# Moving the four-column sums for degree and layernorm shift from VectorE to GpSimd in a graph network kernel

**Trace summary.** One profiled execution on the slowest core, in us unless ns is written; L12 is line 12 of the kernel. 1 busy time (PEld: TensorE's weight loads), 2 busy tenths in 40 slices (PEclk: granted clock), 3 DMA queues, 4 the chain that ended last, 5 costly groups with the idle time before them and its releaser, 6 DMA issues.

```text
span 961.6 us, 17747 instructions
## 1 busy us (share of the span) xinstructions
PE 838.4 (87%) x5081; PEld 451.4 (47%) x5081; DVE 838.1 (87%) x1851; ACT 667.2 (69%) x1163; POOL 603.1 (63%) x523
## 2 busy tenths in 40 slices
PE   2699988898989999898988998889998999989993
PEld 2445444554454444454545454455445444544432
DVE  4888889999899998999889998799989999897776
ACT  0586667677786768677786777767768676876765
POOL 3346665677666777477756667467765677746655
PEclk9999999999999999999999999999999999999997
DMA  5313331134403343033321433113340223203331
GB/s 126 88 24 67 68 76 33 35 77 83 95 21 78 78 88 67 15 77 81 86 55 23 88 78 77 47 35 77 78 96 26 56 56 64 47 13 66 66 74 48
DMA packets 187777, 60.88 MB, mean 63 GB/s; under 512 B 136838, under 2 KB 187660, under 8 KB 187676
## 3 DMA queue, kind: packets, MB, share of 16 engines
q1 hardware_dynamic: 185856, 58.74, 28.0%
q10 hardware_dynamic: 1756, 0.86, 0.4%
q0 software_dynamic: 64, 0.07, 0.1%
HBM read 17.70 MB, written 8.39 MB: 27 GB/s over the span
## 4 chain that ended last, share of the span: by engine, by line
DVE 31%; PE 22%; issue 20%; ACT 18%; DMA 4%; DVEq 3%; POOL 2%; ACTq 0%; POOLq 0%; SPq 0%
DVE half L808 6%; DVE cand L836 6%; ACT r_gate L585 5%; DVE cand L825 5%; DVE agg_lo L830 4%; ACT half L569 3%; ACT z_gate L579 3%; DMA nat<-half 3%; ACT x L547 2%; DVEq L701 2%; ACT w L552 2%; PE ps_r L385 2%; PE ps_z L385 2%; PE ps_r L387 2%; PE ps_r L386 2%
## 5 line engine op out<-in xcount | busy, mean ns | idle before, releaser
L909 POOL TENSOR_TENSOR diff<-h,n_gate 128x512 f32<-128x512 f32 x160 | 207.7, 1298 | 263.2 <-ACT n_gate L619 263.2
L619 ACT ACTIVATE n_gate<-cand,miscT,unscale 128x512 f32<-128x512 f32 x160 | 130.1, 813 | 213.4 <-DVE cand L836 213.2
L914 POOL TENSOR_TENSOR diff<-diff,z_gate 128x512 f32<-128x512 f32 x160 | 236.8, 1480 | 47.2 <-ACT z_gate L579 38.6
L808 DVE SCALAR_TENSOR_TENSOR half<-h,half 128x512 f16<-128x512 f32 x160 | 150.8, 943 | 44.5 <-ACT half L569 44.0
L825 DVE SCALAR_TENSOR_TENSOR cand<-ps_hn,bias_hn,r_gate 128x512 f32<-128x512 f32 x160 | 118.7, 742 | 40.3 <-ACT r_gate L585 27.8
L585 ACT ACTIVATE r_gate<-ps_r,bias_rz,unscale 128x512 f32<-128x512 f32 x160 | 122.5, 766 | 6.7 <-PE ps_r L387 6.0
L579 ACT ACTIVATE z_gate<-ps_z,bias_rz,unscale 128x512 f32<-128x512 f32 x160 | 121.6, 760 | 1.8 <-issue 1.8
L836 DVE TENSOR_TENSOR cand<-ps_in,cand 128x512 f32<-128x512 f32 x160 | 108.8, 680 | 5.0 <-PE ps_in L387 4.8
L830 DVE SCALAR_TENSOR_TENSOR agg_lo<-ps_agg,agg_hi 128x512 f16<-128x512 f32 x160 | 108.7, 679 | 2.7 <-ACT agg_hi L591 2.0
L840 DVE TENSOR_TENSOR h<-n_gate,diff 128x512 f32<-128x512 f32 x160 | 108.9, 680 | 0.7 <-POOL diff L914 0.7
L591 ACT ACTIVATE agg_hi<-ps_agg 128x512 f16<-128x512 f32 x160 | 94.0, 587 | 9.9 <-PE ps_agg L433 9.9
(11 more groups left out here) (136 smaller groups left out, 1915.3 us busy)
## 6 DMA issues: line engine op xcount, KB each, us to landing
adj_raw<-in_adj_dram SPq DMA_DIRECT2D x32, 256.0 KB, 3.1
x_raw<-in_x_dram SPq DMA_DIRECT2D x32, 256.0 KB, 3.5
out_dram<-w SPq DMA_DIRECT2D x32, 256.0 KB, 2.4
nat<-half SPq DMA_TRANSPOSE x128, 3.0
weight_in<-in_L_gnn_weight_dram ACTq DMA_DIRECT2D x1, 320.0 KB, 9.7
w_ih_in<-in_L_gnn_w_ih_dram ACTq DMA_DIRECT2D x1, 192.0 KB, 8.5
w_hh_in<-in_L_gnn_w_hh_dram ACTq DMA_DIRECT2D x1, 192.0 KB, 11.5
w_in<-in_L_gnn_W_dram ACTq DMA_DIRECT2D x1, 64.0 KB
```

Source lines behind the costliest of these rows:

```text
L619: nc.scalar.activation(n_gate[:, s % 2, :], cand[:], ACT.Tanh, bias=biasT[:, 2:3], scale=unscale[:, 2:3]).then_inc(n_done, 1)
L808: nc.vector.scalar_tensor_tensor(half[:, q2, 1, :], h[:, q2, :], MESSAGE_SCALE, half[:, q2, 0, :], ALU.mult, ALU.subtract)\
L909: nc.gpsimd.tensor_tensor(diff[:], h[:, (s - 1) % QUADS, :], n_gate[:, (s - 1) % 2, :], ALU.subtract).then_inc(diff_done, 1)
L914: nc.gpsimd.tensor_tensor(diff[:], diff[:], z_gate[:], ALU.mult).then_inc(zdiff_done, 1)
```

**Starting point.**

| | before |
|---|---|
| median of 3 runs | 962.76 us (960.04 to 963.79) |
| profiled execution, its own time | 963.42 us |
| profiled execution, span | 961.6 us |
| TensorE (PE) busy | 838.4 us, 87% |
| VectorE (DVE) busy | 838.1 us, 87% |
| ScalarE (ACT) busy | 667.2 us, 69% |
| GpSimd (POOL) busy | 603.1 us, 63% |
| chain that ended last | DVE 31%, PE 22%, issue 20%, ACT 18%, DMA 4%, POOL 2% |

**Computes.**

```python
# layer 0, per graph
A = adj * alpha[0] + I
d = A.sum(axis=2) ** -0.5
y = relu((d[:, :, None] * A * d[:, None, :]) @ x @ W.T + b)
x = layernorm(x + y)                   # (v - mean) / sqrt(var + 1e-5)
# layer 1, per graph; E = (adj != 0)
h = x
for l in range(5):
    m = h @ weight[l]
    agg = einsum('ij,id->jd', E, m)
    r = sigmoid(agg @ w_ir.T + b_ir + h @ w_hr.T + b_hr)
    z = sigmoid(agg @ w_iz.T + b_iz + h @ w_hz.T + b_hz)
    n = tanh(agg @ w_in.T + b_in + r * (h @ w_hn.T + b_hn))
    h = (1 - z) * n + z * h
out = layernorm(x + h * nodemask)
```

**Patch.** The operation that made `deg = alpha * deg_sum + 1` on VectorE becomes a product and a sum on GpSimd, ahead of the power. The two operations that made `shift0` and `shift1` on VectorE become a product `minus_mean = mean * -1` and a product `minus_mean * rstd` on GpSimd, behind the power. VectorE no longer waits for `rstd0`, `rstd1`, `deg_sum` or `d_inv`; GpSimd waits for `deg_sum` where it waited for `deg`. Two constant tiles, three tiles for the intermediate values and their semaphores are new (their declarations are left out here).

```diff
@@ -756,13 +764,9 @@
                     def degree(k):
                         m = QUADS * (g + 1) + k
                         dve.wait_ge(adj_in[k], 16 * (g + 2))
-                        wait(dve, deg_done, m)
+                        wait(dve, deg_scaled_done, m)
                         nc.vector.reduce_sum(deg_sum[:], by_graph(adj_raw[:, k, :]), axis=AX_X)\
                             .then_inc(deg_sum_done, 1)
-                        wait(dve, d_inv_done, m)
-                        wait(dve, deg_sum_done, m + 1)
-                        nc.vector.tensor_scalar(deg[:], deg_sum[:], alpha_col[:], 1.0, ALU.mult, ALU.add)\
-                            .then_inc(deg_done, 1)
 
                     def pattern(k):
 
@@ -788,19 +792,6 @@
                         last_statistics()
                     if first_group(before, here) and s == 0:
                         dve.wait_ge(bias_hn_set, 1)
-
-                    k = next_at(s, NORMED, here)
-                    if after and k is not None:
-                        wait(dve, rstd0_done, QUADS * (g + 1) + k + 1)
-                        nc.vector.scalar_tensor_tensor(shift0[:, k, :], mv0[:, k, :, 0], -1.0,
-                                                       rstd0[:, k, :], ALU.mult, ALU.mult)\
-                            .then_inc(shift0_done, 1)
-                    k = last_at(s, LAST_NORMED, here)
-                    if before and k is not None:
-                        wait(dve, rstd1_done, QUADS * (g - 1) + k + 1)
-                        nc.vector.scalar_tensor_tensor(shift1[:, k, :], mv1[:, k, :, 0], -1.0,
-                                                       rstd1[:, k, :], ALU.mult, ALU.mult)\
-                            .then_inc(shift1_done, 1)
 
                     def half_lo():
 
@@ -887,9 +878,11 @@
             pool.dma_start(b0_rows[:], b0.rearrange("(a n) -> a n", a=1).to_broadcast([P, P])).then_inc(scalars_in, 16)
             nc.gpsimd.memset(eps_tile[:], EPS).then_inc(consts_set, 1)
             nc.gpsimd.memset(minus_half[:], -0.5).then_inc(consts_set, 1)
-            pool.wait_ge(consts_set, 2)
-
-            def norm_scale(mv, mv_sem, ve, ve_sem, rstd, rstd_sem, m, k):
+            nc.gpsimd.memset(minus_one[:], -1.0).then_inc(consts_set, 1)
+            nc.gpsimd.memset(one[:], 1.0).then_inc(consts_set, 1)
+            pool.wait_ge(consts_set, 4)
+
+            def norm_scale(mv, mv_sem, ve, ve_sem, rstd, rstd_sem, minus_mean, minus_mean_sem, shift, shift_sem, m, k):
 
                 wait(pool, mv_sem, m + 1)
                 nc.gpsimd.tensor_tensor(ve[:, k, :], mv[:, k, :, 1], eps_tile[:], ALU.add)\
@@ -897,6 +890,12 @@
                 wait(pool, ve_sem, m + 1)
                 nc.gpsimd.tensor_tensor(rstd[:, k, :], ve[:, k, :], minus_half[:], ALU.pow)\
                     .then_inc(rstd_sem, 1)
+                nc.gpsimd.tensor_tensor(minus_mean[:, k, :], mv[:, k, :, 0], minus_one[:], ALU.mult)\
+                    .then_inc(minus_mean_sem, 1)
+                wait(pool, rstd_sem, m + 1)
+                wait(pool, minus_mean_sem, m + 1)
+                nc.gpsimd.tensor_tensor(shift[:, k, :], minus_mean[:, k, :], rstd[:, k, :], ALU.mult)\
+                    .then_inc(shift_sem, 1)
 
             def group(g, par, before, here, after):
                 for s in range(STEPS):
@@ -926,6 +925,13 @@
                     if after and k is not None:
 
                         m = QUADS * (g + 1) + k
+                        wait(pool, deg_sum_done, m + 1)
+                        if not before and not here:
+                            pool.wait_ge(scalars_in, 16 * 2)
+                        nc.gpsimd.tensor_tensor(deg_scaled[:], deg_sum[:], alpha_col[:].to_broadcast([P, BATCH]),
+                                                ALU.mult).then_inc(deg_scaled_done, 1)
+                        wait(pool, deg_scaled_done, m + 1)
+                        nc.gpsimd.tensor_tensor(deg[:], deg_scaled[:], one[:], ALU.add).then_inc(deg_done, 1)
                         wait(pool, deg_done, m + 1)
                         wait(pool, y0_done, m - QUADS + 1)
                         nc.gpsimd.tensor_tensor(d_inv[:, k, :], deg[:], minus_half[:], ALU.pow).then_inc(d_inv_done, 1)
@@ -934,13 +940,15 @@
                         m = QUADS * (g + 1) + k
 
                         wait(pool, x1_done, m - QUADS + 1)
-                        norm_scale(mv0, mv0_done, ve0, ve0_done, rstd0, rstd0_done, m, k)
+                        norm_scale(mv0, mv0_done, ve0, ve0_done, rstd0, rstd0_done,
+                                   minus_mean0, minus_mean0_done, shift0, shift0_done, m, k)
 
                     k = last_at(s, LAST_RSTD, here)
                     if before and k is not None:
                         m = QUADS * (g - 1) + k
 
-                        norm_scale(mv1, mv1_done, ve1, ve1_done, rstd1, rstd1_done, m, k)
+                        norm_scale(mv1, mv1_done, ve1, ve1_done, rstd1, rstd1_done,
+                                   minus_mean1, minus_mean1_done, shift1, shift1_done, m, k)
 
             over_groups(pool, group)
```

More of the change, by code:

```diff
@@ L102, in resnorm_graph_kernel @@
         minus_half = sb("minus_half", [P, BATCH])
+        minus_one = sb("minus_one", [P, BATCH])
+        one = sb("one", [P, BATCH])
         adj_raw = sb("adj_raw", [P, QUADS, COLS])
@@ L107, in resnorm_graph_kernel @@
         deg_sum = sb("deg_sum", [P, BATCH])
+        deg_scaled = sb("deg_scaled", [P, BATCH])
         deg = sb("deg", [P, BATCH])
@@ L120, in resnorm_graph_kernel @@
         rstd0 = sb("rstd0", [P, QUADS, BATCH])
+        minus_mean0 = sb("minus_mean0", [P, QUADS, BATCH])
         shift0 = sb("shift0", [P, QUADS, BATCH])
@@ L140, in resnorm_graph_kernel @@
         rstd1 = sb("rstd1", [P, QUADS, BATCH])
+        minus_mean1 = sb("minus_mean1", [P, QUADS, BATCH])
         shift1 = sb("shift1", [P, QUADS, BATCH])
@@ L183, in resnorm_graph_kernel @@
         deg_sum_done = sem("deg_sum_done")
+        deg_scaled_done = sem("deg_scaled_done")
         deg_done = sem("deg_done")
@@ L197, in resnorm_graph_kernel @@
         rstd0_done = sem("rstd0_done")
+        minus_mean0_done = sem("minus_mean0_done")
         shift0_done = sem("shift0_done")
@@ L229, in resnorm_graph_kernel @@
         rstd1_done = sem("rstd1_done")
+        minus_mean1_done = sem("minus_mean1_done")
         shift1_done = sem("shift1_done")
```

**After the run.** The edit saved 4.7% of the run time.

| | before | after |
|---|---|---|
| median | 961.4 us (959.82 to 963.79) | 916.49 us (915.03 to 918.04) |
| ratio, 95% interval | | 0.953 (0.950 to 0.956) |
| profiled execution, span | 961.6 us | 914.8 us |
| PE busy | 838.4 us | 832.5 us |
| DVE busy | 838.1 us | 785.2 us |

What follows compares the result with a forecast made beforehand. VectorE, busy 87% of the span, was taken to set the pace where the change acts; 16 to 17 us saved, 8 us taken back for GpSimd, net 8 us: 962.8 - 8 = 955 us, range 943 to 971.

Steps and rivals of the forecast that it cites:

- The sum: VectorE operations removed: about 0.5 us a round, 16 to 17 us over 32 rounds; 8 us taken back for GpSimd.
- The degree operation gives its 0.38 us: Degree operation taken off VectorE: claimed to save 0.38 us a round of four steps.
- only 0.15 us counts: First 128x4 shift on VectorE, 722 ns on average: 0.15 us counted, as the half after it would meet the same wait.
- The two small GpSimd operations behind the reciprocal root delay the subtraction: GpSimd behind the first reciprocal root: subtraction delayed by 0.54 us, h held, 0.2 to 0.3 us a round, 8 us taken back.
- The second shift gives nothing: Second shift taken off VectorE: claimed to give nothing, as it lies ahead of an idle stretch of VectorE.
- The two GpSimd operations for degree lie ahead of idle time: Two of six added GpSimd operations a round, 0.27 us each with gaps: claimed to lie ahead of idle time.
- the case for the other side: Small GpSimd operations fall on VectorE's, delaying diff and half 0.5 us a round beyond savings: 16 us, 971 us; slower 0.24.

**Why the prediction was wrong.**

The forecast was 955 us with a range of 943 to 971 us; the kernel took 916.49 us. Faster was right, and the size was not; and most of the gain came from a mechanism that the sum did not have.

The main cause of the 45 us: VectorE's operations that read two tensors from SBUF and GpSimd's operations hold each other up: the one that starts second waits until the first has ended, and the change turned the order round at three kinds of places in each group of 20 steps. The GpSimd operations in question are the subtraction `h - n` and the product of its result with `z`. The residual sum `s` fell from 1.76 to 0.68 us in steps 5, 9 and 13 (its median over the kernel from 1758 to 684 ns), and `half` from 1.76 to 0.68 us in step 19. In steps 7, 11 and 15 the shift took 0.97 us behind GpSimd's subtraction; after the change `half` stands in its place and takes 0.66 us, as it goes ahead of the subtraction. With the degree operation left on VectorE but put a few operations later, where GpSimd's product has ended, the kernel took 940.93 us instead of 963; with two operations added on GpSimd, whose values nobody reads, and nothing taken away, 948.2 us instead of 962. In these two kernels steps 5, 9 and 13 (5.64 us), 7, 11 and 15 (4.75 us) and 19 (5.44 us) come within 0.12 us of what they take after the change (5.52, 4.74 and 5.44 us), with all of VectorE's work left on it. The two gains, 22.5 and 14 us, add up to 37 of the 45 us, but no run had both at once.

This agrees with the Trainium skill, "SBUF — State Buffer", section "Who interferes with whom": a VectorE instruction with two SBUF inputs contends with a GpSimd instruction that reads SBUF, and issue order, not the shape of the operation, decides who blocks. With `s` 0.05 us behind GpSimd's product it took 1.75 us, and 0.10 us ahead of it 0.68 us.

Point by point:

- *"The degree operation gives its 0.38 us"*, once in four steps. This step failed, and it is the largest. The operation that made `deg` on VectorE (0.23 us in these steps) stood ahead of `half` and `s`, which made `s` start 0.05 us too late, behind the product, three times in a group. Taking it away gave 1.1 us a time. Moved alone it gave 27 us, where the operation and its waits had 13.6 us. The trace before held the sign: `s` had a mean of 1349 ns with a median of 1758 and a smallest of 679, and took 0.69 us in the one kind of step that has no degree operation. There it starts 0.17 us ahead of the product:

```profile
487.63 0.69 DVE L724 SCALAR_TENSOR_TENSOR s<-y,x_raw 128x512 f32<-128x512 f32 x1
...
487.80 1.65 POOL L914 TENSOR_TENSOR diff<-diff,z_gate 128x512 f32<-128x512 f32 x1 [0.76 <-ACT z_gate L579]
```

- *Of the first layernorm's shift, 0.72 us on average, only 0.15 us counts, as the half after it "would meet the same wait".* As a statement on the shift alone it was right: with that shift left out and GpSimd as before, `half` took up to 1.51 us in its place, and the kernel gained 4 us (0.14 us for each of the 32), not the 25.8 us that the shift and its waits had. It failed for the change, because the change also moves GpSimd's subtraction. After it `half` took 0.66 us there.
- *The two small GpSimd operations behind the reciprocal root delay the subtraction, `h` is held, and this costs 8 us.* The cost itself was about right: VectorE's wait for GpSimd ahead of `h` grew from 0.7 to 7.4 us. What the step left out is that the same delay lets `half` go first: the subtraction of step 19 starts 0.70 us behind `half`, and no longer 0.19 us ahead of it. This gives more than the wait costs, so that the sign of the step as a whole was wrong. With two such operations only added, the kernel was 14 us faster.
- *The second shift gives nothing, since idle time of VectorE follows it.* No run took it alone, and this is open. Its steps, 8, 12 and 16, stayed at 5.51 to 5.52 us, though VectorE then waited 0.33 us for GpSimd ahead of `h` in them. With two operations added on GpSimd and the shift left on VectorE they took 5.68 us, and the shift could take 1.22 us (0.15 us before). So beside the delay of GpSimd it may well have been worth taking away, by some 0.16 us a time (5.68 less 5.52), an estimate.
- *The two GpSimd operations for degree lie ahead of idle time.* This held: with the degree operation alone moved, GpSimd's idle time before the subtraction went from 263.2 to 223.4 us, and VectorE's wait for it ahead of `h` stayed at 0.7 us.
- *Small operations on both engines fall on each other and cost 16 us* was the case for the other side. Such meetings are there (a GpSimd product of four columns took 0.73 us where it takes 0.20 us alone), but the kernel gained 45 us with them.

The deeper fault was one of method. The sum priced each removed operation by its own duration and treated the durations of the others as fixed, in a trace that already showed one operation, `s`, at 1.76 us where it started 0.05 us behind GpSimd's product and at 0.69 us where it started 0.17 us ahead of it.

**What to carry to other kernels.**

When a VectorE operation of one shape has two durations in a trace (here 0.68 and 1.76 us, with no idle time before either), look at what GpSimd runs at its start. The longer one hides a wait, and what it can cost is what is left of the GpSimd operation then running. Before pricing an operation to be removed or moved, list the contending pairs behind it and by how much each is late or early: here closing a gap of 0.05 us gave 1.1 us, on an engine that set the pace in that step, and opening it again would take them back. Changing the order alone can give most of what moving the work gives, 22.5 of 27 us for the degree operation here. Even delaying GpSimd can: 14 of 18 us for the shifts.

**What the runs showed of the hardware.**

- The wait on the other engine is counted as busy time of the waiting instruction. It also hits tiny operations: a shift of 128x4 took 0.97 us where it takes 0.15 us alone, and a degree operation of 128x4 took 1.23 us where it takes 0.22 us. The latter reads one tensor from SBUF. "SBUF — State Buffer" of the Trainium skill, in "Who interferes with whom", names `tensor_scalar` among the operations that can enter a 2-port mode and then contend. The 1.23 us agree with that; in which mode the operation ran, no run shows.
- Operations of VectorE with an operand in PSUM ran at their usual length beside GpSimd's: `cand<-ps_hn` took 0.75 us from 528.64 and `agg_lo` 0.68 us from 529.31 while the product with `z_gate` ran (528.02 to 529.73 us after the change), where their means over the kernel are 745 and 680 ns.
- The hold-up goes both ways: GpSimd's product took 1.71 us where `s` was first and 1.26 us where it was not, so 0.45 us on GpSimd, which had 0.74 us of idle time ahead of it, bought 1.07 us on VectorE.
- The Trainium skill, "Perfetto Trace Analysis", section "Optimizing Scalar/DVE Operations", says that offloading between VectorE and GpSimd might not help, as they share a port. Here the offload gave 4.7%, so it did help, and for the most part through the order of access, not through the work removed.
